# A one-core graph layer: one gathered tile of each group by TensorE in float32r, instead of one of every second group in bfloat16

**Trace summary.** How to read it: one execution, slowest core, us unless ns; L and a number is a source line. 1 busy time by engine, 2 the same in 40 slices (tenths; PEclk the granted TensorE clock), 3 DMA queues, 4 the chain that set the end, 5 groups by cost and what they waited for, 6 DMA issues and landing times.

```text
span 3840.6 us, 50984 instructions
## 1 busy us (share of the span) xinstructions
PE 2911.4 (76%) x15973; PEld 1658.5 (43%) x15973; DVE 1383.1 (36%) x2210; ACT 354.0 (9%) x537; POOL 2881.5 (75%) x3041
## 2 busy tenths in 40 slices
PE   3437878777777778778788788788887777787885
PEld 2324444444444444444444444444444444444443
DVE  3223334334334334334334334334334333334333
ACT  1111001001001001001001000000001010010000
POOL 7777777777777777777777777777777777777775
PEclk7558899899899999998888989889889999888886
DMA  4222222222222222222222222222222222222221
GB/s 113 52 47 44 48 44 48 44 45 49 44 44 49 45 44 48 44 48 46 44 46 47 45 46 46 45 46 46 44 46 48 44 46 46 45 46 46 44 48 35
DMA packets 247194, 182.13 MB, mean 47 GB/s; under 512 B 118066, under 2 KB 197170, under 8 KB 246914
## 3 DMA queue, kind: packets, MB, share of 16 engines
q0 software_dynamic: 97184, 99.71, 14.2%
q1 hardware_dynamic: 143968, 68.97, 6.6%
q10 hardware_dynamic: 6018, 13.16, 1.2%
HBM read 178.37 MB, written 3.21 MB: 47 GB/s over the span
## 4 chain that ended last, share of the span: by engine, by line
POOL 57%; issue 25%; DMA 9%; PE 5%; DVE 3%; POOLq 1%; DVEq 1%; ACT 0%; SPq 0%
POOL rows L211 57%; DMA rows<-x_rows,index 5%; DMA index<-src_groups 3%; PE far_x L438 3%; PE win L268 1%; PE ps_node L310 1%; DVE rows L452 0%; DVE far_picked L446 0%; PE ps_half L303 0%; DVEq L289 0%; DVE far_hot L428 0%; PE pre L247 0%; POOLq L209 0%; PE ps_node L303 0%; DVE msg L259 0%
## 5 line engine op out<-in xcount | busy, mean ns | idle before, releaser
L211 POOL DMA_INDIRECT rows<-x_rows,index x3037 | 2881.3, 949 | 931.8 <-issue 908.6
L438 PE MATMUL far_x<-x_parts,far_hot 128*128 128x512 bf16 x7254 | 1660.0, 389 | 129.1 <-DVE far_hot L428 129.1
L438 PEld LDWEIGHTS far_x<-x_parts,far_hot 128*128 128x128 bf16 x7254 | 712.8, 100 | 1085.0 <-issue 305.9
L268 PE MATMUL win<-onehot,msg 128*64 128x64 f32 x6448 | 563.0, 254 | 757.8 <-DVE hT L293 576.2
L268 PEld LDWEIGHTS win<-onehot,msg 128*64 128x64 f32 x6448 | 502.7, 164 | 927.7 <-issue 452.2
L259 DVE TENSOR_TENSOR msg<-pre,rows 128x512 f32<-128x512 f32 x403 | 278.3, 690 | 1692.2 <-DMA rows<-x_rows,index 1144.1
L247 PE MATMUL pre<-We_diag,edge 128*128 128x256 f32 x1612 | 542.2, 471 | 1.9 <-DMA edge<-edge_groups 1.9
L275 ACT ACTIVATE msg<-msg 128x512 f32<-128x512 f32 x403 | 253.7, 630 | 3032.1 <-DVE msg L259 3032.1
L247 PEld LDWEIGHTS pre<-We_diag,edge 128*128 128x128 f32 x1612 | 395.4, 245 | 64.5 <-DMA edge<-edge_groups 2.7
L428 DVE TENSOR_TENSOR far_hot<-far_key,dve_const 128x1664 bf16<-128x1664 int32 x186 | 351.1, 1888 | 6.4
L293 DVE TENSOR_TENSOR hT<-win,hT 64x64 f32 x403 | 87.4, 217 | 620.0 <-PE win L268 428.2
(11 more groups left out here) (59 smaller groups left out, 252.2 us busy)
## 6 DMA issues: line engine op xcount, KB each, us to landing
edge<-edge_groups SPq DMA_DIRECT2D x403, 128.0 KB
rows<-x_rows,index POOLq DMA_INDIRECT x3037
far_src<-far_rows SPq DMA_DIRECT2D x186, 64.0 KB, 2.9
index<-src_groups SPq DMA_DIRECT2D x403, 4.0 KB
x_rest<-x_classes ACTq DMA_DIRECT2D x8, 416.0 KB, 3.2
hT<-x_T ACTq DMA_DIRECT2D x2, 1568.0 KB, 14.7
xc<-x_chunks ACTq DMA_DIRECT2D x14, 224.0 KB
out<-y ACTq DMA_DIRECT2D x14, 224.0 KB, 1.9
```

The source lines that it names most:

```text
L211: pool.indirect_dma_start(out=rows[:, s, t * D:(t + 1) * D], out_offset=None, in_=x, in_offset=bass.IndirectOffsetOnAxis(ap=index[:, s, t: ...
L268: mm = nc.tensor.matmul(win[0:D, 0:WIN], msg[:, s, t * D:(t + 1) * D], onehot[:, s, t, :], start=(t == 0), stop=(t == TG - 1))
L438: mm = nc.tensor.matmul(far_x[:], far_hot[:, k, :], x_parts[:, part, k * CX:(k + 1) * CX], start=(k == 0 and part == 0), stop=(k == NCLASS ...
```

**Timings so far.**

- time, median of 3 executions (lowest to highest): 3837.81 us (3836.56 to 3840.69)
- span of the profiled execution: 3840.6 us; the timed execution nearest to it took 3840.69 us
- busy GpSimd (POOL): 2881.5 us, 75%
- busy TensorE matmuls (PE): 2911.4 us, 76%
- busy VectorE (DVE): 1383.1 us, 36%
- busy ScalarE (ACT): 354.0 us, 9%
- mean granted TensorE clock: 0.869
- chain that ended last: POOL 57%, issue 25%, DMA 9%, PE 5%, DVE 3%

**Task.**

```python
def _L0_gnn_ref(x, edge_index, edge_attr, We, be, W1, b1, W2, b2, eps_gin, gamma, beta):
    src, dst = (edge_index[0], edge_index[1])
    msg = jax.nn.relu(x[src] + edge_attr @ We + be)
    aggr = jax.ops.segment_sum(msg, dst, num_segments=x.shape[0])
    h = (1.0 + eps_gin) * x + aggr
    h = jax.nn.relu(h @ W1 + b1) @ W2 + b2
    h = jnp.where(h >= 0, h, NEG_SLOPE * h)
    mu = jnp.mean(h, axis=-1, keepdims=True)
    var = jnp.mean((h - mu) ** 2, axis=-1, keepdims=True)
    return (h - mu) / jnp.sqrt(var + LN_EPS) * gamma + beta
...
x = _layernorm(x + _L0_gnn_ref(x, edge_index, edge_attr_32, ...), axis=-1)
```

**Patch.** x is held in two float32r parts (the part that a copy to float32r keeps, and the rest) instead of three bfloat16 parts, so a far tile takes 26 matmuls instead of 39. Every group from the 13th to the last but one has a far tile: 390 tiles instead of 186. Its one-hot matrix is float32r too and has two buffers; VectorE makes it three groups ahead, TensorE multiplies two groups ahead, and VectorE picks the rows one group ahead. The masked source numbers come from a table that is made in the first turn and stored to device memory. The pairs of groups are given up for single groups, and the node stage on VectorE and ScalarE is spread over the six groups of a turn. The splitting of x and the tables take place in the first two turns.

```diff
-FAR_TURN = 5
-NFAR = (TURNS - FAR_TURN) * SLOTS
+FAR_TURN = 2
+FAR_FROM = FAR_TURN * TURN
+NFAR = NG - 1 - FAR_FROM
 CB = 8
 CLASS = CB * P
 NCLASSES = -(-N // CLASS)
 CX = CB * D
-PIECES = 8
-PIECE = NCLASSES * CX // PIECES
-assert P * CB == CLASS and CLASS & (CLASS - 1) == 0 and PIECE * PIECES == NCLASSES * CX
-assert PIECES == 2 * (FAR_TURN - 1)
+PIECES = NCLASSES
+PIECE = CX
...
-        x_parts = sb("x_parts", [P, 3, NCLASSES * CX], BF16)
-        x_rest = sb("x_rest", [P, PIECE])
-        far_src = sb("far_src", [P, P], I32)
+        x_parts = sb("x_parts", [P, 2, NCLASSES * CX], F32R)
+        x_class = sb("x_class", [P, 2, CX])
         far_key = sb("far_key", [P, P], I32)
-        far_hot = sb("far_hot", [P, NCLASSES, P], BF16)
-        far_col = sb("far_col", [P, NFAR], I32)
-        far_block = sb("far_block", [P, NFAR], I32)
-        far_mask = sb("far_mask", [P, NFAR, CB])
+        far_hot = sb("far_hot", [P, 2, NCLASSES, P], F32R)
+        key_table = sb("key_table", [P, TABLES, P], I32)
+        block_int = sb("block_int", [P, P], I32)
+        block_table = sb("block_table", [P, TABLES, P], BF16)
+        identity = sb("identity", [P, P], BF16)
+        src_rows = wide_hot[:].rearrange("p t w -> p (t w)")[:, 0:P * TG].bitcast(I32).rearrange("p (e t) -> p e t", t=TG)
+        far_mask = sb("far_mask", [P, NFAR, CB], BF16)
...
-            far_q = next(f for f in range(q % SLOTS, TURN, SLOTS) if is_far(f))
             if not far:
                 return 16 * TG * filled(turn, q)
-            left_out = (1 if q >= far_q else 0) - FAR_TURN
-            return turn * (16 * (2 * TG - 1)) + 16 * (TG * (q // SLOTS + 1) - left_out)
-
-
-
+            before = 16 * TG * 2 * FAR_TURN
+            return before + 16 * (TG - 1) * (2 * (turn - FAR_TURN) + q // SLOTS + 1)
...
         def far_index(turn, q):
-            return (turn - FAR_TURN) * SLOTS + q // 2
-
-        def act_load_piece(act, r):
-            act.wait_ge(part_copied, 3 * r + 1)
-            act.dma_start(x_rest[:], x_classes[bass.ds(r, 1)].rearrange("a p f -> (a p) f")).then_inc(piece_loaded, 16)
-
-        def act_copy_parts(act, r):
-
-            act.wait_ge(piece_loaded, 16 * (r + 1))
-            for part in range(3):
-                if part:
-                    act.wait_ge(part_taken, 2 * r + part + 1)
-                nc.scalar.activation(x_parts[:, part, bass.ds(r * PIECE, PIECE)], x_rest[:], ACT.Copy).then_inc(part_copied, 1)
-
-        def dve_take_parts(dve, r):
-            for part in range(2):
-                dve.wait_ge(part_copied, 3 * r + part + 2)
-                nc.vector.tensor_tensor(x_rest[:], x_rest[:], x_parts[:, part, bass.ds(r * PIECE, PIECE)],
-                                        ALU.subtract).then_inc(part_taken, 1)
+            return TURN * (turn - FAR_TURN) + q
+
+        def act_load_class(act, k):
+            if k >= 2:
+                act.wait_ge(rest_made, k - 1)
+            act.dma_start(x_class[:, k % 2, :], x_classes[k]).then_inc(class_loaded[k % 2], 16)
+
+        def act_head(act, k):
+
+            act.wait_ge(class_loaded[k % 2], 16 * (k // 2 + 1))
+            nc.scalar.activation(x_parts[:, 0, k * CX:(k + 1) * CX], x_class[:, k % 2, :], ACT.Copy).then_inc(head_made, 1)
+
+        def dve_rest(dve, k):
+
+            dve.wait_ge(head_made, k + 1)
+            nc.vector.tensor_tensor(x_parts[:, 1, k * CX:(k + 1) * CX], x_class[:, k % 2, :],
+                                    x_parts[:, 0, k * CX:(k + 1) * CX].bitcast(F32), ALU.subtract).then_inc(rest_made, 1)
+
+        def sp_src_rows(sp, j):
+
+            if j:
+                sp.wait_ge(table_made, j)
+            first, n = FAR_FROM + j * P, TABLE_ROWS[j]
+            sp.dma_start(src_rows[0:n], src[first:first + n]).then_inc(src_rows_loaded, 16)
+
+        def dve_table(dve, j):
+
+            n = TABLE_ROWS[j]
+            dve.wait_ge(src_rows_loaded, 16 * (j + 1))
+            nc.vector.tensor_scalar(block_int[0:n], src_rows[0:n, :, TG - 1], P.bit_length() - 1, CB - 1,
+                                    ALU.logical_shift_right, ALU.bitwise_and).then_inc(block_cut, 1)
+            nc.vector.tensor_scalar(key_table[0:n, j, :], src_rows[0:n, :, TG - 1], ~((CB - 1) * P), None,
+                                    ALU.bitwise_and)
+            dve.wait_ge(block_cut, j + 1)
+            nc.vector.tensor_copy(block_table[0:n, j, :], block_int[0:n]).then_inc(table_made, 1)
+
+        def sp_store_keys(sp):
+
+            sp.wait_ge(table_made, TABLES)
+            for j, n in enumerate(TABLE_ROWS):
+                sp.dma_start(far_keys[j * P:j * P + n, :], key_table[0:n, j, :]).then_inc(keys_stored, 16)
+            sp.wait_ge(keys_stored, 16 * TABLES)
+
+        def pe_turn_blocks(pe):
+
+            pe.wait_ge(identity_made, 1)
+            pe.wait_ge(table_made, TABLES)
+            for j, n in enumerate(TABLE_ROWS):
+                mm = nc.tensor.matmul(ps_half[:, j * P:j * P + n], block_table[0:n, j, :], identity[0:n, 0:n],
+                                      start=True, stop=True)
+            mm.then_inc(blocks_turned, 1)
...
         def dve_far_masks(dve):
-            dve.wait_ge(far_col_loaded, 16)
-            nc.vector.tensor_scalar(far_block[:], far_col[:], P.bit_length() - 1, CB - 1, ALU.logical_shift_right,
-                                    ALU.bitwise_and).then_inc(far_mask_step, 1)
-            dve.wait_ge(far_mask_step, 1)
-            nc.vector.tensor_tensor(far_mask[:], far_block[:].unsqueeze(2).to_broadcast((P, NFAR, CB)),
-                                    win_numbers[:, 0:CB].unsqueeze(1).to_broadcast((P, NFAR, CB)),
-                                    ALU.is_equal).then_inc(far_mask_step, 1)
-            dve.wait_ge(far_mask_step, 2)
+
+            dve.wait_ge(blocks_turned, 1)
+            nc.vector.tensor_tensor(far_mask[:], ps_half[:, 0:NFAR].unsqueeze(2).to_broadcast((P, NFAR, CB)),
+                                    numbers[:, 0:CB].unsqueeze(1).to_broadcast((P, NFAR, CB)),
+                                    ALU.is_equal).then_inc(mask_made, 1)
+            dve.wait_ge(mask_made, 1)
         def dve_far_hot(dve, turn, q):
             i = far_index(turn, q)
             dve.wait_ge(far_loaded, 16 * (i + 1))
-            nc.vector.tensor_scalar(far_key[:], far_src[:], ~((CB - 1) * P), None, ALU.bitwise_and).then_inc(far_keyed, 1)
-            dve.wait_ge(far_keyed, i + 2)
             dve.wait_ge(far_summed, i + 1)
-            nc.vector.tensor_tensor(far_hot[:], far_key[:].unsqueeze(1).to_broadcast((P, NCLASSES, P)),
+            nc.vector.tensor_tensor(far_hot[:, q % 2, :, :], far_key[:].unsqueeze(1).to_broadcast((P, NCLASSES, P)),
                                     class_nodes.unsqueeze(2).to_broadcast((P, NCLASSES, P)),
                                     ALU.is_equal).then_inc(far_hot_ready, 1)
         def pe_far(pe, turn, q):
+
             i = far_index(turn, q)
             pe.wait_ge(far_hot_ready, i + 2)
-            pe.wait_ge(far_picked_step, 2 * i + 1)
+            pe.wait_ge(far_masked, i + 1)
             for k in range(NCLASSES):
-                for part in range(3):
-                    mm = nc.tensor.matmul(far_x[:], far_hot[:, k, :], x_parts[:, part, k * CX:(k + 1) * CX],
-                                          start=(k == 0 and part == 0), stop=(k == NCLASSES - 1 and part == 2))
+                for part in range(2):
+                    mm = nc.tensor.matmul(far_x[:], far_hot[:, q % 2, k, :], x_parts[:, part, k * CX:(k + 1) * CX],
+                                          start=(k == 0 and part == 0), stop=(k == NCLASSES - 1 and part == 1))
             mm.then_inc(far_summed, 1)
         def dve_far_pick(dve, turn, q):
+
             i = far_index(turn, q)
-            dve.wait_ge(far_summed, i + 2)
-            dve.wait_ge(far_picked_step, 2 * i + 1)
+            dve.wait_ge(far_summed, i + 3)
+            dve.wait_ge(far_row_ready, i + 1)
             nc.vector.tensor_tensor(
                 far_picked[:], far_x[:].rearrange("p (f b) -> p f b", b=CB),
-                far_mask[:, bass.ds(i, 1), :].to_broadcast((P, D, CB)), ALU.mult).then_inc(far_picked_step, 1)
-            dve.wait_ge(far_picked_step, 2 * i + 2)
+                far_mask[:, bass.ds(i, 1), :].to_broadcast((P, D, CB)), ALU.mult).then_inc(far_masked, 1)
+            dve.wait_ge(far_masked, i + 2)
             dve.wait_ge(rows_added, TURN * turn + q + 1)
-
-            reduced = nc.vector.tensor_reduce(rows[:, q % SLOTS, (TG - 1) * D:], far_picked[:], AX_X, ALU.add)
-            reduced.then_inc(far_row_ready, 1)
-            dve.wait_ge(far_row_ready, i + 1)
-            dve.sem_inc(far_picked_step, 1)
+            nc.vector.tensor_reduce(rows[:, q % SLOTS, (TG - 1) * D:], far_picked[:], AX_X,
+                                    ALU.add).then_inc(far_row_ready, 1)
...
         def sp_far(sp, turn, q):
             i = far_index(turn, q)
             sp.wait_ge(far_hot_ready, i + 1)
```

(263 more changed lines are left out.)

94 lines of the change are left out of this document (42 added, 52 removed).

**Estimate beforehand.** GpSimd's indirect DMAs were taken to bound the kernel: 204 fewer at 1.25 us save 255 us, giving about 3,583 us; possible TensorE lead (3,740 us) raised the forecast to 3,610 us, between 3,575 and 3,760 us.

**Effect.** Run time went down by 6.7%.

The changed kernel takes 3582.82 us (median of four executions, 3582.46 to 3583.33), beside 3838.43 us before (median of four, 3836.56 to 3840.69). The ratio is 0.9333, with a 95% interval of 0.9322 to 0.9345: 255.6 us less. The profiled execution took 3582.75 us, with a span of 3581.0 us.

A forecast was written before the change was run, and what follows sets the result against it.

The forecast's parts named there:

- GpSimd's issues bound the kernel: GpSimd's stream of indirect DMAs, one every 1.25 us: 204 fewer save 255 us and give about 3,583 us.
- the term for TensorE: TensorE's groups from the 13th on: if float32r matmuls carry a load excess, 9.2 us a group and 3,740 us in all.
- the 0.04 that was feared: TensorE's far tile: weight loads make a matmul take 0.26 us instead of 0.22, so 26 take 6.8 us.
- the 27 us: Total time: the likeliest case put at 3,610 us, above GpSimd's 3,583, in case TensorE leads.
- The low sum for a group: TensorE at bfloat16 pace: 26 matmuls 5.7 us, window 1.15, sums about 1.3, a group 8.2 us, fitting 8.75.
- TensorE's clock would rise rather than fall: TensorE, at 0.88 before the change, will idle less, so its clock should rise; no size given.
- VectorE was put at about 5 us a group: VectorE: 3.5 us a group plus half a far tile more makes about 5 us of 8.75, and fits.
- The setup: The new setup, beside the gathers of the first 12 groups, should cost under 10 us.
- The way to a slower kernel: TensorE's float32r at half the bfloat16 pace: 13.9 us a group, some 5,570 us; chance of slower 0.08.

**Why the prediction was right, and where its number was too long.**

The main cause of the measured 255.6 us is that GpSimd issues 204 indirect DMAs fewer, at 1.25 us each (255 us). GpSimd's stream of issues was the limit before and is the limit after: with the gaps between its DMAs it fills 3813.1 of 3840.6 us before and 3553.4 of 3581.0 us after. The chain that ended last ran through DMAs for 35% of the span after, but only 28.3 us of GpSimd's idle time ended with anything but its own gap. Three runs of the changed kernel bear it out. With an eighth DMA put back in each of the 390 groups, into a buffer that nothing reads, the kernel took 4066.7 us, 1.24 us more for each. With TensorE's gather cut to half of its matmuls it took 3582.3 us, as the full one does. With one DMA fewer still in each group it fell to 3407.5 us, and then the chain lay on TensorE (96%).

Point by point:

- That GpSimd's issues bound the kernel and that 204 fewer give about 3,583 us was right: 3582.8 us. That it agrees to the microsecond is partly chance, as the spans of the two profiled executions differ by 259.6 us and not 255.
- The step that missed is the term for TensorE. The prediction divided the 1.03 us of four records of float32 matmuls of 256 columns by four, read 0.26 us where the pace alone gives 0.22, and took the difference for the cost of loading four-byte weights. With that it put a far tile at 6.8 us and a group at 9.2 us, and set 3,610 us between GpSimd's bound of 3,583 and TensorE's of 3,740. But the 1.03 us hold the 0.38 us of the last record from start to end, so the starts are (1.03 - 0.38) / 3 = 0.22 us apart: that row shows no cost of the loads. Read in the same way, float32r matmuls start 0.236 us apart and bfloat16 ones 0.216, an excess of 0.02 us, half of the 0.04 that was feared. A group that TensorE paced took 8.2 us, 8.3 with the node stages' matmuls, under GpSimd's 8.75. Below the slower engine's pace such a term costs nothing, so no part of the 27 us was due. Where either of two engines can lead, the time is the longer of two sums, and a value between them is the likeliest only if both sums are in real doubt.
- The low sum for a group, 5.7 us for the tile, 1.15 for the window and 1.3 for the sums, gave the measured 8.2 us in part by luck. From start to start, with six DMAs a group, the tile took 6.21 us, the window 1.08 and the sums 0.90: the tile was put too short, and the other two too long, as a burst begins before the last matmul of the one before it ends.
- TensorE's load was near enough to matter all the same. With six DMAs a group the time gained showed 0.45 us a group of room, 5% of the group. With the 390 tiles in 39 bfloat16 matmuls the kernel took 4366.3 us, 13.7% above the kernel before.
- That TensorE's clock would rise rather than fall was right: 1.00 in the stretch from 2,000 to 2,500 us, where before it was 0.88. It was busy for 486 us of that stretch instead of 401. With half of the gather's matmuls left out it was busy for 369 us, and the clock was 0.89. That kernel took as long as the full one, so the higher clock by itself saved nothing; whether the full gather would fit into a group at 0.89 isn't shown.
- VectorE was put at about 5 us a group. It was 278.8 us in 500 us, that is 57 groups, so 4.9 us.
- The setup was put at under 10 us. GpSimd issued 115 DMAs in the first 150 us, one more than before, so it cost nothing that can be seen.
- The way to a slower kernel was float32r at half the bfloat16 pace. The 0.236 us against 0.216 us from start to start rules it out. The Trainium skill says, in "FP8 and Floating Point Precision", TensorE Precision Notes, that reduced-precision float32 is read as four bytes and cut to 22 bits, while true float32 takes four passes through the array. The trace agrees with both, if float32r is that reduced form: 512 float32r columns go at about the bfloat16 pace, a single pass, while a true float32 matmul of 256 columns, which the trace shows as two records 0.217 us apart, takes 0.43 us, four times what 256 columns take in bfloat16.

What stays open: the change also gave up the pairs, looked further ahead and spread the node stage. None of this was tried alone, so it isn't shown how much of TensorE's room it makes, nor what float32r does in the old schedule. Why a float32r matmul takes 0.02 us more than a bfloat16 one isn't shown either.

**What to carry to other kernels.**

A queue of small indirect DMAs can be the limit at a busy share of 75%: add the fixed gap between issues to the busy time, and price work moved off it by the issue. Work given to another engine in exchange is free as long as that engine stays the faster one in each group, here at 8.3 us against 8.75, so first make it short enough to fit (26 matmuls, not 39) and then move as much as fits. The pace of matmuls is read from start to start: the length of a short burst divided by its count holds a share of the last one's end, here 0.26 us for 0.22. A busy share of 95% does not make an engine the limit; halving its work, or adding to its rival's, tells which of the two is.

**What the runs showed of the hardware.**

In a burst at full clock, float32r matmuls of 128x128 by 512 columns, with a weight load for each, start (6.28 - 0.389) / 25 = 0.236 us apart, bfloat16 ones (8.59 - 0.379) / 38 = 0.216 us. The time of the last matmul is taken off, as it lasts longer than the step to the next. The float32r loads take twice as long as the bfloat16 ones. The first fence is of the kernel after, the second of the kernel before (durations in ns, min/median/max):

```profile
L491 PEld LDWEIGHTS far_x<-x_parts,far_hot x10140: 186/188/337, 128.3 to 3538.4; 128*128 128x128 f32 x199
L491 PE MATMUL far_x<-x_parts,far_hot x10140: 387/389/988, 128.4 to 3538.6; 128*128 128x512 f32 x199
```

```profile
L438 PEld LDWEIGHTS far_x<-x_parts,far_hot x7254: 95/98/258, 292.5 to 3784.2; 128*128 128x128 bf16 x197
L438 PE MATMUL far_x<-x_parts,far_hot x7254: 377/379/634, 292.9 to 3784.4; 128*128 128x512 bf16 x197
...
L247 PE MATMUL pre<-We_diag,edge x1612: 379/379/792, 17.4 to 3794.5; 128*128 128x256 f32 x180
```

A load of 188 ns is shorter than the 236 ns from one matmul to the next, so it can hide behind them. The Trainium skill says, in "TensorE: Matmul & The Clock Gate", Weight-path perf modes, that fast weight load, about twice as fast, is on for 128 weights of a type other than float32; 188 against 98 ns agrees, if float32r counts as float32 there.

The kernel issues two float32 matmuls of 256 columns in each of its 403 groups, and the last line has 1,612 records, two for each. At (1.03 - 0.379) / 3 = 0.217 us from start to start, such a matmul takes 0.43 us, where 256 columns at the bfloat16 pace take 0.108.

GpSimd's price of an indirect DMA of 128 rows did not depend on what TensorE and VectorE did beside it. It issued 400 or 401 in 500 us in three kernels in which TensorE was busy for 369, 401 and 486 us of them, and VectorE for 273, 185 and 279.
